# First stage split into a score loop and a feature loop, degrees moved to later stages, one ScalarE step moved

## What was changed

In `project`, each tile's rows are measured and their root and shift formed one tile at a time (GpSimd does the root), the product of the weight with the attention vectors is made on TensorE from a turned weight, and a first loop over the tiles makes all scores (both parts in one product, the second turned back), keeping the turned rows in place of x. A second loop makes all features. The casts of the adjacency are spread over both loops, ScalarE stores the scores in the second loop and loads those of the first round of `attend`, which no longer loads them. The row sums of the transposed adjacency stay with the cast; those of the sum of both come with the addition in `dense`; `queries` works out the two kinds of degrees from them. In the second diffusion step ScalarE's second sign count goes ahead of its fourth copy. One small buffer of the first diffusion step has a new address. The diff below is cut to the new code; the lines that it takes the place of in `project` stand in the listing above.

```diff
+    w_t = m.f32(136, KT, D)
+    both_t = m.f32(136, N, parts=2 * H)
...
+            load_x(0)
             sp.dma_start(w_sb, weight.rearrange("(k p) n -> p k n", p=P)).then_inc(w_in, 16)
-            for c in range(4):
-                sp.dma_start(x_sb[:, 4 * c:4 * c + 4, :], rows(x)[:, 4 * c:4 * c + 4, :]).then_inc(x_in[c], 16)
-            def load(t, lane, group):
+            for c in range(1, 4):
+                load_x(c)
+            for t in range(NT):
                 wait(sp, adj_cast, t - 3)
...
+            pool.memset(a_heads, 0.0).then_inc(zeroed, 1)
+            for t in range(NT):
+                pool.wait_ge(aggregated, t + 1)
+                pool.tensor_scalar(rstd_of[:, t:t + 1], moments[:, t % 2, 1:2], 1.0, LN_EPS, ALU.mult, ALU.add).then_inc(padded, 1)
+                pool.wait_ge(padded, t + 1)
+                pool.tensor_tensor(rstd_of[:, t:t + 1], rstd_of[:, t:t + 1], m.minus_half[:, :], ALU.pow).then_inc(power, 1)
...
+            def measure(t):
+                if t % 4 == 0:
+                    dve.wait_ge(x_in[t // 4], 16)
+                dve.bn_stats(m.stats[:, t, :], x_sb[:, t, :]).then_inc(measured, 1)
+                dve.wait_ge(measured, t + 1)
+                wait(dve, power, t - 1)
+                dve.bn_aggr(moments[:, t % 2, :], m.stats[:, t, :]).then_inc(aggregated, 1)
+
+            def shift(t):
+                dve.wait_ge(aggregated, t + 1)
+                dve.wait_ge(power, t + 1)
+                dve.scalar_tensor_tensor(shift_of[:, t:t + 1], moments[:, t % 2, 0:1], -1.0, rstd_of[:, t:t + 1],
+                                         ALU.mult, ALU.mult).then_inc(shifted, 1)
...
+            def keep_w_a():
+                dve.wait_ge(w_a_made, 1)
+                dve.tensor_scalar(w_a.rearrange("p k n -> p (k n)"), ps_wa[:, 0:KT * 2 * H], 0.0, None, ALU.add).then_inc(w_a_kept, 1)
+
+            def keep_turned(t):
+                dve.wait_ge(turned, t + 1)
+                dve.tensor_scalar(x_sb[:, t, :], ps_t[t % 2], 0.0, None, ALU.add).then_inc(h_t_kept, 1)
+
+            def keep_both(t):
+                dve.wait_ge(both_done, t + 1)
+                dve.tensor_scalar(both_t[:, tile_rows(t)], ps_u[0:2 * H, (t % 2) * P:(t % 2 + 1) * P], 0.0, None,
+                                  ALU.add).then_inc(both_kept, 1)
+
+            def keep_d(t):
+                dve.wait_ge(flipped, t + 1)
+                dve.tensor_scalar(d_col[:, t, :], ps_d[:, (t % 2) * 2 * H + H:(t % 2 + 1) * 2 * H], 0.0, None,
+                                  ALU.add).then_inc(d_kept, 1)
...
+            for t in range(2, NT + 4):
+                if t < NT:
+                    measure(t)
+                if t - 2 < NT:
+                    keep_turned(t - 2)
+                if t == 2:
+                    keep_w_a()
+                if 3 <= t < NT + 3:
+                    keep_both(t - 3)
+                if t >= 4:
+                    keep_d(t - 4)
+                if t < NT:
+                    shift(t)
...
+            chain.link(dve.tensor_scalar(top_head, top_head, 1.0 - SLOPE, None, ALU.mult))
+            dve.tensor_scalar(u_t, u_t, top_head, EXP_CAP, ALU.add, ALU.min).then_inc(u_done, 1)
...
         def _(act):
-            act.dma_start(a_sb[:, 0, :], on_all(a1)).then_inc(a_in, 16)
-            act.dma_start(a_sb[:, 1, :], on_all(a2)).then_inc(a_in, 16)
-            act.activation(top[:, 2, 0:1], m.minus_half[:, :], ACT.Exp)
-            act.wait_ge(shift, 1)
-
...
+            act.activation(warm, m.minus_half[:, :], ACT.Exp)
+
+            def rectify(t):
+                act.wait_ge(shifted, t + 1)
+                wait(act, turned, t - 1)
+                act.activation(h[:, t % 2, :], x_sb[:, t, :], ACT.Relu, scale=rstd_of[:, t:t + 1],
+                               bias=shift_of[:, t:t + 1]).then_inc(h_done, 1)
+
+            def cast(t):
+                act.wait_ge(adj_landed[t % 4], 16 * (t // 4 + 1))
+                act.activation(m.adj_t[:, t, :], adj_in[t % 4], ACT.Copy,
+                               accum_out=m.inv_sqrt_degree[:, t:t + 1]).then_inc(adj_cast, 1)
+
+            def keep_feats(t):
                 act.wait_ge(feats_done, t + 1)
-                act.activation(feats[:, t, :], ps_w, ACT.Copy).then_inc(feats_kept, 1)
-            walk(act, tile, 4)
+                act.activation(feats[:, t, :], ps_f[t % 2], ACT.Copy).then_inc(feats_kept, 1)
+
+            rectify(0)
+            for k in range(KT):
+                act.wait_ge(w_turned, k + 1)
+                act.activation(w_t[:, k, :], ps_w[k], ACT.Copy).then_inc(w_t_kept, 1)
+            for t in range(1, NT):
+                rectify(t)
+                if t >= 7 and t % 2 == 1:
+                    cast((t - 7) // 2)
+            for t in range(NT):
+                keep_feats(t)
+                if t < 11:
+                    cast(t + 5)
+                if t == 5:
+                    act.wait_ge(u_done, 1)
+                    act.dma_start(u_rows, u_t).then_inc(u_stored, 16)
+                if t == 8:
+                    act.wait_ge(u_stored, 16)
+                    act.dma_start(u_first, u_rows[0:4, 0:HALF].partition_broadcast(P)).then_inc(u_landed, 16)
             act.wait_ge(base_done, 1)
             act.activation(m.dst_floor, d_col, ACT.Exp, scale=SLOPE)
+            act.wait_ge(u_landed, 16)
...
+            def turn(t):
                 pe.wait_ge(h_done, t + 1)
-                wait(pe, h_t_done, t)
+                wait(pe, h_t_kept, t - 1)
...
+                    last = pe.transpose(ps_t[t % 2][:, k * P:(k + 1) * P], h[:, t % 2, k * P:(k + 1) * P], m.eye[:, :])
+                last.then_inc(turned, 1)
+
+            def both_parts(t):
+                pe.wait_ge(h_t_kept, t + 1)
+                wait(pe, both_kept, t)
                 for k in range(KT):
-                    last = pe.matmul(ps_w, h_t[:, k, :], w_sb[:, k, :], start=k == 0, stop=k == KT - 1)
+                    last = pe.matmul(ps_u[0:2 * H, (t % 2) * P:(t % 2 + 1) * P], w_a[:, k, :], x_sb[:, t, k * P:(k + 1) * P],
+                                     start=k == 0, stop=k == KT - 1)
+                last.then_inc(both_done, 1)
...
+            def flip(t):
+                pe.wait_ge(both_kept, t + 1)
+                wait(pe, d_kept, t)
+                pe.transpose(ps_d[:, (t % 2) * 2 * H:(t % 2 + 1) * 2 * H], both_t[:, tile_rows(t)],
+                             m.eye[0:2 * H, 0:2 * H]).then_inc(flipped, 1)
...
+            def project_rows(t):
+                wait(pe, feats_kept, t - 1)
+                for k in range(KT):
+                    last = pe.matmul(ps_f[t % 2], x_sb[:, t, k * P:(k + 1) * P], w_sb[:, k, :], start=k == 0, stop=k == KT - 1)
                 last.then_inc(feats_done, 1)
...
+            pe.wait_ge(w_in, 16)
+            for k in range(KT):
+                for f in range(KT):
+                    last = pe.transpose(ps_w[k][:, f * P:(f + 1) * P], w_sb[:, f, k * P:(k + 1) * P], m.eye[:, :])
+                last.then_inc(w_turned, 1)
+            turn(0)
+            pe.wait_ge(a_placed, 4)
+            pe.wait_ge(w_t_kept, KT)
+            for f in range(KT):
                 for k in range(KT):
-                    pe.matmul(ps_s[:, 0:H], h_t[:, k, :], w_a[:, 1, k * H:(k + 1) * H], start=k == 0, stop=k == KT - 1)
-                for k in range(KT):
-                    last = pe.matmul(ps_s[0:H, 256:256 + P], w_a[:, 0, k * H:(k + 1) * H], h_t[:, k, :],
-                                     start=k == 0, stop=k == KT - 1)
-                last.then_inc(parts_done, 1)
-
-            def sum_columns(t):
-                pe.wait_ge(adj_cast, t + 1)
-                first, final = isinstance(t, int) and t == 0, isinstance(t, int) and t == NT - 1
-                for c in range(4):
-                    last = pe.matmul(degree_row[:, c * BANK:(c + 1) * BANK], m.ones16[:, :],
-                                     m.adj_t[:, t, c * BANK:(c + 1) * BANK], start=first, stop=final)
-                last.then_inc(sum_row, 1)
-            walk(pe, tile, 4)
-            sum_columns(NT - 1)
-            pe.wait_ge(top_t, 1)
-            pe.transpose(ps_small[0:H, 0:P], top[:, 0, :], m.eye[:, :]).then_inc(top_row, 1)
-            pe.wait_ge(top_bc, 1)
-            pe.matmul(ps_small[:, P:P + H], top_wide, m.eye[0:H, 0:H], start=True, stop=True).then_inc(top_all, 1)
-            pe.wait_ge(cols_kept, 1)
+                    last = pe.matmul(ps_wa[:, f * 2 * H:(f + 1) * 2 * H], w_t[:, k, f * P:(f + 1) * P],
+                                     a_heads[:, k * 2 * H:(k + 1) * 2 * H], start=k == 0, stop=k == KT - 1)
+            last.then_inc(w_a_made, 1)
+            turn(1)
+            pe.wait_ge(w_a_kept, 1)
+            for t in range(2, NT + 3):
+                if t < NT:
+                    turn(t)
+                if t - 2 < NT:
+                    both_parts(t - 2)
+                if t >= 3:
+                    flip(t - 3)
             for t in range(NT):
```

(162 more changed lines are left out.)

## What the kernel has to compute

```python
h = jnp.maximum(_layernorm(x), 0.0)                      # x is 2048 x 512
# layer 0: attention with 8 heads of 64 features
Wh = jnp.einsum('nf,hfd->hnd', h, W)
e_src = jnp.einsum('hnd,hd->hn', Wh, a1)
e_dst = jnp.einsum('hnd,hd->hn', Wh, a2)
e = jax.nn.leaky_relu(e_src[:, :, None] + e_dst[:, None, :], 0.2)
att = jax.nn.softmax(jnp.where(adj[None] > 0, e, NEG), axis=-1)
...                                                      # att @ Wh, elu, four dense layers
# layer 1: two diffusion steps over a top-p cut of softmax(Q K^T) and over the row-normalised adj
R = (adj + I) / clip(rowsum(adj + I), 1e-12)
...
# layer 2 needs the degrees of the symmetric adjacency
adj2 = (adj + adj.T) * 0.5 + I
dinv = jnp.where(deg > 0, deg ** (-0.5), 0.0)            # deg = rowsum(adj2)
...                                                      # layer 3: adj @ (h @ weight) + bias
```

## Where the time went without the edit

| what | value |
|---|---|
| median of 3 runs | 2425.99 us (2425.42 to 2428.23) |
| the profiled execution: time, span | 2423.52 us, 2421.6 us |
| PE busy, share of the span | 2022.5 us, 84% |
| DVE busy | 1507.1 us, 62% |
| ACT busy | 1075.8 us, 44% |
| POOL busy | 333.2 us, 14% |
| mean granted clock of TensorE | 0.934 |

### One profiled run, no edit

One profiled execution on the slowest core, in us unless ns is written; L12 is line 12 of the kernel. 1 busy time (PEld: TensorE's weight loads), 2 busy tenths in 40 slices (PEclk: granted clock), 3 DMA queues, 4 the chain that ended last, 5 costly groups with the idle time before them and its releaser, 6 DMA issues. The chain is left out here.

```text
span 2421.6 us, 29999 instructions
## 1 busy us (share of the span) xinstructions
PE 2022.5 (84%) x9099; PEld 901.4 (37%) x9099; DVE 1507.1 (62%) x4286; ACT 1075.8 (44%) x1261; POOL 333.2 (14%) x493
## 2 busy tenths in 40 slices
PE   3969999997655899999993778787878767999999
PEld 1542222222233444444441333333333333444444
DVE  4128999995456766666642888888888858222311
ACT  1427777773123233332324776767767715311100
POOL 0001111110621111111111010101000008000120
PEclk9979999998877999999996889898999888999999
DMA  5411011002751000000005000000000018020001
GB/s 217 143 56 42 1 35 35 1 0 88 278 211 47 21 31 30 26 30 30 29 28 196 1 20 10 20 10 20 10 20 10 18 60 297 9 91 0 0 31 39
DMA packets 58977, 135.54 MB, mean 56 GB/s; under 512 B 6696, under 2 KB 13736, under 8 KB 54760
## 3 DMA queue, kind: packets, MB, share of 16 engines
q1 hardware_dynamic: 58576, 133.80, 15.6%
q10 hardware_dynamic: 288, 0.52, 0.1%
HBM read 95.44 MB, written 38.86 MB: 55 GB/s over the span
## 5 line engine op out<-in xcount | busy, mean ns | idle before, releaser
L533 DVE SCALAR_TENSOR_TENSOR arena<-arena,scratch 128x1024 f32<-128x1024 f32 x256 | 312.8, 1285 | 37.8 <-ACT arena L510 37.8
L510 ACT ACTIVATE arena<-arena,scratch 128x1024 f32<-128x1024 f32 x256 | 273.1, 1138 | 94.0 <-PE banks L582 83.8
L576 PE MATMUL banks<-arena,scratch 128*64 128x512 f32 x1024 | 240.0, 608 | 33.3 <-DVE arena L533 26.5
L1559 ACT ACTIVATE scratch<-arena 128x2048 int8<-128x2048 f32 x80 | 160.0, 2000 | 71.7 <-DVE arena L1446 69.4
L1243 PE MATMUL banks<-arena 128*128 128x512 f16 x768 | 175.2, 381 | 12.5 <-DVE arena L1087 12.5
L1638 PE MATMUL banks<-arena 128*128 128x512 f16 x768 | 173.8, 379 | 0.1
L1565 ACT ACTIVATE scratch<-arena 128x2048 int8<-128x2048 f32 x80 | 160.0, 2000 | 2.1
L1675 PE MATMUL banks<-arena 128*128 128x512 f16 x512 | 115.8, 385 | 40.9 <-ACT arena L1585 40.9
L576 PEld LDWEIGHTS banks<-arena,scratch 128*64 128x64 f32 x1024 | 68.7, 138 | 201.3 <-issue 140.6
L582 PE MATMUL banks<-arena,ones 128*32 128x512 f32 x1024 | 123.1, 598 | 0.0
L1261 PE MATMUL banks<-arena 128*128 128x512 f16 x512 | 116.9, 382 | 1.6 <-ACT arena L1179 1.6
(11 more groups left out here) (316 smaller groups left out, 3414.4 us busy)
## 6 DMA issues: line engine op xcount, KB each, us to landing
arena<-in_adj_t SPq DMA_DIRECT2D x16, 1024.0 KB, 4.9
arena<-in_adj SPq DMA_DIRECT2D x16, 1024.0 KB, 8.7
arena<-u_rows SPq DMA_DIRECT2D x4, 2048.0 KB, 9.7
mean_rows<-arena SPq DMA_DIRECT2D x16, 512.0 KB, 5.8
x_rows<-arena SPq DMA_DIRECT2D x32, 256.0 KB, 3.2
y_rows<-arena SPq DMA_DIRECT2D x32, 256.0 KB, 2.0
arena<-y_rows SPq DMA_DIRECT2D x32, 256.0 KB, 3.0
arena<-mean_rows SPq DMA_DIRECT2D x16, 512.0 KB, 5.7
```

The lines of the kernel that those rows point to most:

```text
L510: act.activation(weights[:, slot * 4 + q, :], u_all[r % 2][:, q, :], ACT.Exp, bias=bias).then_inc(exp_done, 1)
L533: dve.scalar_tensor_tensor(w, w, d_at(m.dst_floor, t, quad * 4 + q), m.adj_t[:, t, half * HALF:(half + 1) * HALF], ALU.max, ALU.mult).then ...
L576: pe.matmul(ps_sum[pair][64 * q:64 * q + 64, c * BANK:(c + 1) * BANK], own[:, slot, (2 * pair + q) * HD:(2 * pair + q + 1) * HD], weights[ ...
L1559: act.activation(junk, e_of[nxt], ACT.Sign, bias=of(nxt, NEG_C), accum_out=of(nxt, SIGNS)).then_inc(signed, 1)
```

## A guess before measuring

The prediction took TensorE's late start and the tail to bound the first stage, and VectorE, idling for ScalarE's relu sum, the second step: 2426 - 46 - 27 + 2 = 2355 us, range 2338 to 2376 us.

## Measured

The edit saved 3.2% of the run time.

The changed kernel takes 2348.09 us (median of 4 runs, 2344.86 to 2350.45); the kernel before took 2425.7 us in its 4 runs beside them. The ratio is 0.9679, with a 95% interval of 0.9662 to 0.9695: 3.2% faster. The profiled execution took 2350.45 us, with a span of 2348.6 us.

A forecast was written before the change was run, and what follows sets the result against it.

The forecast's parts named there:

- the tail: End of the first stage: 31 us between the last feature products and the attention, holding degrees, a pow and the scores' load.
- The score loop: First of two new loops in the first stage: TensorE starts near 14 us, 3.5 us a tile, end near 76 us.
- a ring through four engines: In the score loop: shift, rectification, four turns and eight small products, two copies, next shift; 3.5 us a tile.
- three rows of the old first stage: Old timings behind the score tile estimate, including a rectification of 0.81 us, a bn_stats of 0.68 us and a copy of 0.69 us.
- one pow of the closing stage: A pow of 0.87 us, taken as running beside the ring when estimating 3.5 us a score tile.
- The feature loop: Second new loop of the first stage: products about 3.5 us a tile, 56 us, ending near 132 us; attention near 136 us.
- The second step: Second diffusion step: sign count moved into ScalarE's 2.43 us wait, relu sum 1.9 us sooner, fourteen turns, 27 us gained.
- The cost of the degrees elsewhere: Degrees worked out in the dense and query stages: perhaps 2 us lost.
- The strongest way to a slower kernel: TensorE at lower clock all first stage: score tile 5 us, feature tile 6.9 us; 2458 us, second step's gain absorbed; slower: 0.02.

## Looking back

### Why the prediction was right, and which of its terms were off

The forecast was 2355 us within 2338 to 2376 us; 2348.1 us was measured, 2425.7 us before. It named two gains, 46 us up to the attention's first exponential and 27 us in the second diffusion step, and a cost of 2 us. The traces gave 53.2 us, 29.0 us and, against them, 9.2 us in all other places (7.9 us of it in the three stages between); the misses partly cancel, and that is luck.

**The main cause: the first stage starts earlier and ends without a tail.** Of the 73.0 us between the two profiled executions, 53.2 us are won up to the attention's first exponential. TensorE's first instruction comes at 12.2 us instead of 38.1 us, and the first exponential comes 1.2 us behind the last instruction of TensorE's loops instead of 28.8 us. The loops in between take 115.1 us where the one loop took 114.9 us. With TensorE's start alone held back from 12.2 to 30.2 us, the first exponential came 17.9 us later and the kernel took 2367.3 us: the start counts in full. With the load of the first scores alone put back behind the stage, the wait of 10.3 us was back and the kernel took 2357.9 us. With the degrees left out of the kernel before, it took 2415.9 us instead of 2428.2 us, and its first exponential came 11.5 us sooner. These are three separate parts of the same path, and the start, 25.8 us, is the largest. The rest of the tail, some 6 us with the search for the largest score and the store of the scores, was put back in no run by itself.

**That the degrees cost only their tail** was what the forecast built on (it counted the 31 us behind the last products, and took nothing from the loop for the column sums), and it was right. Without the sums a tile of the old loop still took 6.94 us: TensorE had done the 1.02 us of sums while it would have waited for VectorE's copy, and the wait then showed as 0.89 us of idle TensorE. Counting busy time, 16 tiles of 1.02 us, would have promised 16 us that were not there.

**The score loop was mis-sized, but little.** The forecast let TensorE start at 14 us, by an estimate for which it named no row, closed a ring through four engines, put 3.5 us on a tile and ended the loop at 76 us. The start came at 12.2 us and the end at 71.5 us, 4.5 us sooner: 1.8 us at the start and 2.7 us in the loop. The ring is in the trace, but it takes 2.99 us a tile where TensorE's clock is granted in full (2.4 GHz) and 4.19 to 4.33 us in four tiles where it was at half (1.2 GHz). So two misses cancel here too: the tiles at the full clock were shorter than forecast, and the four at half clock were not in the sum. The estimate rested on three rows of the old first stage and on one pow of the closing stage; that pow, 0.87 us, took 0.55 us here, and the ring does not wait for it.

**The feature loop was right**: 56 us forecast, 55.8 us measured (71.5 to 127.3 us), about 3.43 us a tile. The 4 us that the forecast set between its end and the attention were 1.2 us. With the 4.5 us of the score loop's end that explains the 7 us by which this term was too small.

**The second step was right in mechanism and size.** The forecast was 1.9 us in each of fourteen turns, because the sign count moves into ScalarE's 2.43 us wait for TensorE. VectorE's waits for ScalarE's sums and counts fell by 28.5 us and the stage by 29.0 us. With the order alone put back, the stage took 696.0 us again, the waits returned to 40.9 and 17.3 us, and the kernel took 2373.5 us. VectorE is the busiest engine of the step (548 of its 696 us before, 546 of 667 us after), so what it no longer waits the step no longer takes.

**The cost of the degrees elsewhere**, forecast at 2 us, cannot be told from the spread of the stage. `dense` was 5.6 us longer in the trace, but its additions took 2.57 us each with the row sums and 2.60 us without, and the stage varies: with the old addition it took 119.1 and 122.3 us in two kernels, with the new one 124.7, 121.8, 121.5 and 121.5 us in four. Its two rows over the stage, before and after (us; busy us of each engine; granted clock, DMA share, GB/s):

```profile
593.00:712.10 119.10, 73.12 (x155) 29.45 (x153) 62.74 (x55) 13.94 (x22) 50.72 (x33) 0.86 0.76 285
```

```profile
540.70:665.40 124.70, 72.89 (x153) 29.33 (x151) 62.46 (x71) 13.94 (x21) 50.75 (x33) 0.82 0.74 272
```

All engines are busy for the same time within 0.3 us. What differs is the rate of the transfers, 285 and 272 GB/s, and the granted clock, 0.86 and 0.82. VectorE's additions waited 54.3 us for transfers before and 61.1 us after, which is more than the whole difference; why the rate varies was not tried.

**The strongest way to a slower kernel**, TensorE at the lower granted clock through the whole stage, came true in small: four score tiles took up to 4.33 us, not the 5 us of the forecast, and cost some 5 us together; no feature tile ran at the lower clock (granted clock 1.00 from 71.5 to 127.3 us).

### What to carry to other kernels

Read a stage by its two ends before its middle: what passes before the first instruction of the engine that works through the stage, and what lies between its last one and the next stage's first, counts one to one, and here it was all of the gain of a rewritten loop. Work that an engine does while it would otherwise wait for another costs nothing, so its busy time is not what taking it out brings. When an engine waits in order on something that comes late, look for an independent instruction behind that wait that feeds the full engine, and put it ahead.

### What the runs showed of the hardware

The first stage of the changed kernel and that of the kernel with only the second step's order put back have the same code, yet their score loops differ. Windows of the two traces (us; busy us of PE, PEld, DVE, ACT, POOL; granted clock, DMA share, GB/s), the changed kernel first:

```profile
22.00:40.00 18.00, 13.07 (x57) 8.07 (x58) 7.70 (x24) 3.26 (x5) 3.60 (x10) 0.55 0.40 165
```

```profile
22.00:40.00 18.00, 11.72 (x77) 7.91 (x77) 9.49 (x31) 5.87 (x7) 4.46 (x12) 0.91 0.39 161
```

In the one, four tiles ran at the lower of TensorE's two levels, 1.2 GHz, with four turns of 128x128 in 1.08 to 1.12 us; in the other one tile did, and the rest ran at 2.4 GHz with 0.66 us. The score loop ended at 71.5 and 67.6 us, and the stage at 128.4 and 124.5 us: three more tiles at the lower level, 1.33 us each, are the 4 us. Two more traces hold this loop. In the changed kernel with TensorE's start held back, four tiles ran at the lower level again; with the load of the first scores put back, one. So some 4 us of a kernel of 2348 us hang on when the clock is granted.

TensorE had worked from 12 us on in both, with waits of 1.2 us in each tile of the loop. The column of the granted clock reads 1.00 for the changed kernel from 0 to 20 us, 0.60 from 20 to 25 us, 0.50 from 25 to 35 us and 1.00 from 40 us on. For the first part the durations do not bear it out, as four turns at 15.7 us took as long as those at the lower level later:

```profile
15.70 1.06 PE L416 MATMUL banks<-eye,arena 128*128 128x128 f32 x4
```

The first score tile at the upper level started at 39.3 us in the one kernel and at 26.4 us in the other. The page "TensorE: Matmul & The Clock Gate" of the Trainium skill, Part 1 on the clock gate, says that the throttled state is the default, that activity releases it, and that the moment varies from run to run. The traces agree that the moment varies, here by 13 us; that the throttled state is the default the column does not show. Whether filling the waits would bring the rise sooner was not tried.
